# A two-layer graph kernel: bias and output sums taken off accumulating DMAs, the opening rebuilt from row tiles, and a written-out order for opening, loop and end on every engine

## The chip, the cores and the metric

The kernel runs on one core of one Trainium2 chip. The time is that of the device for one execution, in microseconds (us), as the median of the runs; a profile is taken of one further execution. The engines are TensorE (PE, matrix products and transposes), VectorE (DVE), ScalarE (ACT), GpSimd (POOL) and SyncE (SP, which here only issues DMAs). Each executes its own list of instructions in order, and they meet by semaphores.

## The reference

There are 8 batches of 1024 nodes with 256 features, one adjacency matrix `adj` (1024 x 1024, float32) for all of them, and two layers:

```
h  = relu(layernorm(x))
x  = x + dinv[n] * sum_m adj[n, m] * dinv[m] * (h[m] @ weight) + bias       # dinv = rowsum(adj) ** -0.5
h  = relu(layernorm(x)) @ W                                                 # 'g1' in the kernel
e  = leaky_relu(h.a1[n] + h.a2[m]) * adj[n, m]                              # s_col, s2: the two scores
x  = x + elu(softmax(e, over m) @ h + beta * h)
```

## The kernel before

All float32 products are made from float16 halves (a `_hi` part and the rest, `_lo`), three matmuls for one: hi.hi, hi.lo, lo.hi. A batch is 8 row tiles of 128 nodes. The names of the steps, each a small function on its engine:

- Opening: `adj` comes in four DMAs of two row tiles (`cut` 0 to 3). PE turns each row tile through `tr_ps`, ACT and DVE split it (`adjT_hi`, `adjT_lo`). Half of the row sums (`deg`) are taken by ACT, half by DVE; POOL makes `dinv` of all 1024 in one chain once the last is there. Only then can the first batch be normalised, because layer 1 scales `h` by `dinv` (sc1 = rstd * dinv).
- Layer 1 of a batch: `stats_1` (DVE), `rstd_1` and `norm_1` (POOL), `relu_1` and `hi_1` (ACT), `split_1` (POOL), two DMA transposes (SP, `turn_h1`: `h1T_hi`, `h1T_lo`), `project_0` (PE, 4 pieces of 12 matmuls of 128x256), `hi_g0` (ACT), `lo_g0` (DVE), `mix` (PE, 4 pieces j of 48 matmuls with the turned adjacency), and `x1_stats_2` (DVE: `xmid` = mix * dinv_out + xin, and its statistics).
- The bias goes into `xin` by an accumulating DMA that POOL issues (`add_bias`, 2 per batch, 512 KB each).
- Layer 2 up to its scores: `norm_2`, `relu_2`, `hi_2`, `split_2`, two transposes (`turn_h2`), `project_1` (PE, 8 row tiles, two buffers in `hw_ps`), `hi_g1` (ACT), `lo_g1`, `keep_s` (DVE), `spread_s2` (PE, 8 float32 transposes).
- Attention, for each row tile t: `relu` (ACT), `leaky_relu`, `mask_max` (DVE), `exp` (ACT), `add_beta` (DVE), `hi_p` (ACT), `lo_p` (DVE), two transposes (`turn_p`, SP), `attend` (PE, 24 matmuls).
- Output, for each pair of row tiles j: `elu` (ACT), `elu_sums` (DVE, one instruction for each row tile), `add_out` (POOL issues an accumulating DMA of 256 KB, `elu_neg` onto `xmid`), `store` (SP). `xmid` has two buffers, so a batch's `x1_stats_2` waits for the store of the batch two earlier.

The order on each engine is a function `run(b, s, q)`, written out by hand: it holds the steps of three batches around batch b. Opening and end are the same `run` with the steps of missing batches left out (`run(-1)`, `run(0)`, then a loop of two iterations with two `run` each for batches 1 to 4, then `run(5)` to `run(8)`), after a straight opening.

Of the kernel before, what the change touches and what calls it, by code (L numbers as in the profile page):

```python
# [30 lines left out]
def two_layers(nc, x, adj, w0, bias, w1, a, beta, out):  # L31
    with ExitStack() as ctx:
# [38 lines left out]
        bias_rows = sb("bias_rows", [P, C], F32)  # L71
# [11 lines left out]
        dinv_out = sb("dinv_out", [P, NT], F32)  # L83
# [32 lines left out]
        small_loaded = sem("small_loaded")  # L116
        adj_loaded = [sem(f"adj_loaded_{cut}") for cut in range(ADJ_CUTS)]
        x_loaded = [sem(f"x_loaded_{parity}") for parity in range(2)]
        out_added = [sem(f"out_added_{j}") for j in range(PAIRS)]
        out_stored = [[sem(f"out_stored_{parity}_{j}") for j in range(PAIRS)] for parity in range(2)]  # L120
        consts, bias_ready, passed = map(sem, ("consts", "bias_ready", "passed"))
        wa_dot, wa_scaled, w_hi_made, wa_hi_made, w_split = map(sem, ("wa_dot", "wa_scaled", "w_hi_made", "wa_hi_made", "w_split"))
        deg_even, deg_odd, dinv_made = map(sem, ("deg_even", "deg_odd", "dinv_made"))
# [3 lines left out]
        biased = [sem(f"biased_{k}") for k in range(NK)]  # L127
# [14 lines left out]
        elu_exp, elu_relu, elu_sum = map(sem, ("elu_exp", "elu_relu", "elu_sum"))  # L142
# [52 lines left out]
        def _(sp):  # L197
# [15 lines left out]
            def turn_h1(bb, s, q, k):  # L213
# [3 lines left out]
                sp.dma_start_transpose(h1T_hi[:, halves(k), :], hi[:].rearrange("p t c -> p (t c)")).then_inc(h1T_hi_landed[k], 16)  # L217
                wait_first(sp, h1_split, NK * bb + k + 1)
# [748 lines left out]
```

## Time and profile before

| | us |
|---|---|
| median of 3 runs | 548.91 (547.66 to 558.35) |
| the profiled execution's own time | 556.13 |
| span in its profile, first to last instruction | 554.3 |

Sums below are made against the profiled execution. A stage is the stretch from one batch's `spread_s2` to the next batch's. In rows of the trace L12 is a line of the kernel before; `PEld` is the loading of weights, which lies beside the matmuls; SPq and POOLq are the queues that issue DMAs. A line such as `[1.89 <-DMA pT_lo<-score]` says how long the engine had stood idle before the instruction, and what ended that.

### The profile page before, as it was taken

To read this page: it belongs to the slowest core of one execution; us is meant where nothing else is said; L and a number is where in the kernel's file an instruction comes from. 1 tells how busy PE (TensorE), PEld (TensorE's weight loads), DVE (VectorE), ACT (ScalarE), POOL (GpSimd) and SP (SyncE) were. 2 spreads that over 40 slices of the span, in tenths; PEclk is the share of its full clock that TensorE was granted. 3 is DMA by queue.
4 is the path that set the end of the run, shared out by engine and by line. 5 is a ranking of instruction groups with operands and counts; after the bars stand their busy time and mean duration, and the time that the engine had idled before them with its cause. 6 is when DMAs were issued, how large, how long until landed. Compare 5 with 4: busy or idle time off the path is not lost.

```text
span 554.3 us, 11473 instructions
## 1 busy us (share of the span) xinstructions
PE 462.9 (84%) x3968; PEld 398.2 (72%) x3968; DVE 442.1 (80%) x956; ACT 407.2 (73%) x667; POOL 210.0 (38%) x235
## 2 busy tenths in 40 slices
PE   1707958998999879998799989997999899976772
PEld 1606846876888658876688778876888798865561
DVE  3753333898999779988699899988999899889970
ACT  1751353888978778797588898878878896889861
POOL 2050451357325633536234644563355423520010
PEclk9967996998999989999899999999999999998897
DMA  8646464499799996999699999999898999879885
GB/s 285 235 65 88 59 152 58 78 164 207 144 172 184 225 172 132 177 191 192 105 168 193 223 158 172 195 207 172 163 175 166 162 175 151 150 133 191 153 155 131
DMA packets 234953, 89.77 MB, mean 162 GB/s; under 512 B 204432, under 2 KB 229648, under 8 KB 234896
## 3 DMA queue, kind: packets, MB, share of 16 engines
q1 hardware_dynamic: 220864, 71.33, 67.3%
q0 software_dynamic: 13056, 16.78, 19.9%
q10 hardware_dynamic: 976, 0.92, 0.6%
q8 instruction: 34, 0.56, 0.4%
q14 instruction: 23, 0.19, 0.1%
HBM read 13.50 MB, written 8.39 MB: 39 GB/s over the span
## 4 chain that ended last, share of the span: by engine, by line
PE 40%; DVE 16%; DMA 13%; SPq 11%; issue 8%; ACT 7%; POOL 4%; POOLq 0%; DVEq 0%; ACTq 0%
PE mix_ps L596 8%; PE mix_ps L597 8%; PE mix_ps L598 8%; DMA h1T_lo<-h_lo 4%; SPq L236 4%; PE tr_ps L668 4%; PE tr_ps L669 4%; PE tr_ps L672 4%; DVE score L819 3%; DMA out_x<-xmid 3%; DVE elu_neg L843 3%; SPq L234 3%; DMA adj_rows<-in_adj 3%; DVE score L804 2%; ACT p_hi L482 2%
## 5 line engine op out<-in xcount | busy, mean ns | idle before, releaser
L596 PE MATMUL mix_ps<-g_hi,adjT_hi 128*128 128x256 f16 x512 | 139.6, 273 | 0.8 <-DVE g_lo L753 0.8
L598 PE MATMUL mix_ps<-g_hi,adjT_lo 128*128 128x256 f16 x512 | 139.6, 273 | 0.0
L597 PE MATMUL mix_ps<-g_lo,adjT_hi 128*128 128x256 f16 x512 | 139.6, 273 | 0.0
L668 PE MATMUL tr_ps<-g_hi,pT_hi 128*128 128x256 f16 x512 | 118.4, 277 | 12.1 <-DMA pT_hi<-p_hi 11.0
L669 PE MATMUL tr_ps<-g_lo,pT_hi 128*128 128x256 f16 x512 | 118.2, 277 | 0.0
L482 ACT ACTIVATE p_hi<-score 128x1024 f16<-128x1024 f32 x64 | 67.7, 1057 | 38.6 <-DVE score L832 38.5
L819 DVE SCALAR_TENSOR_TENSOR score<-tr_ps,s_col,score 128x1024 f32<-128x1024 f32 x64 | 81.4, 1272 | 0.4 <-ACT score L467 0.3
L824 DVE CUSTOM_DVE_ANT_0 score<-score,adj_rows 128x1024 f32<-128x1024 f32 x64 | 79.3, 1239 | 0.9 <-DVE score L819 0.7
L338 POOL DMA_DIRECT2D xmid<-elu_neg x32 | 28.9, 904 | 130.4 <-DVE elu_neg L843 130.4
L804 DVE TENSOR_TENSOR score<-score,p_hi 128x1024 f16<-128x1024 f32 x64 | 77.6, 1213 | 0.9 <-ACT p_hi L482 0.8
L472 ACT ACTIVATE score<-score,neg_max 128x1024 f32<-128x1024 f32 x64 | 73.3, 1146 | 6.7 <-DVE neg_max L827 6.7
L467 ACT ACTIVATE score<-s_rows,s_col 128x1024 f32<-128x1024 f32 x64 | 72.3, 1148 | 0.6 <-DMA pT_lo<-score 0.6
L672 PE MATMUL tr_ps<-g_hi,pT_lo 128*128 128x256 f16 x512 | 68.1, 277 | 2.1 <-DMA pT_lo<-score 2.1
L668 PEld LDWEIGHTS tr_ps<-g_hi,pT_hi 128*128 128x128 f16 x512 | 51.0, 100 | 21.1 <-issue 9.8
L596 PE MATMUL mix_ps<-w_hi,h1T_hi 128*128 128x256 f16 x128 | 37.7, 294 | 27.1 <-DMA h1T_lo<-h_lo 22.6
L596 PE MATMUL hw_ps<-w_hi,h2T_hi 128*128 128x259 f16 x128 | 36.9, 288 | 25.5 <-DVE g_lo L809 7.9
L672 PEld LDWEIGHTS tr_ps<-g_hi,pT_lo 128*128 128x128 f16 x512 | 50.7, 100 | 9.5 <-DMA pT_lo<-score 3.0
L669 PEld LDWEIGHTS tr_ps<-g_lo,pT_hi 128*128 128x128 f16 x512 | 50.9, 99 | 6.5
L596 PEld LDWEIGHTS mix_ps<-g_hi,adjT_hi 128*128 128x128 f16 x512 | 50.1, 98 | 6.9 <-DVE g_lo L753 1.0
L598 PEld LDWEIGHTS mix_ps<-g_hi,adjT_lo 128*128 128x128 f16 x512 | 50.1, 98 | 5.8
L597 PEld LDWEIGHTS mix_ps<-g_lo,adjT_hi 128*128 128x128 f16 x512 | 50.1, 98 | 5.8
L326 POOL TENSOR_TENSOR h_lo<-h_f,h_hi 128x1024 f16<-128x1024 f32 x16 | 34.4, 2149 | 43.4 <-ACT h_hi L453 43.4
(78 smaller groups left out, 902.0 us busy)
## 6 DMA issues: line engine op xcount, KB each, us to landing
xin<-in_x SPq DMA_DIRECT2D x8, 1024.0 KB, 6.0
xin<-bias_rows POOLq DMA_DIRECT2D x16, 512.0 KB, 7.7
xmid<-elu_neg POOLq DMA_DIRECT2D x32, 256.0 KB, 4.1
out_x<-xmid SPq DMA_DIRECT2D x32, 256.0 KB, 3.9
adj_rows<-in_adj SPq DMA_DIRECT2D x4, 1024.0 KB, 15.1
pT_hi<-p_hi SPq DMA_TRANSPOSE x64, 3.6
pT_lo<-score SPq DMA_TRANSPOSE x64, 3.4
score<-in_L_gnn_weight ACTq DMA_DIRECT2D x1, 256.0 KB, 4.9
```

The costliest lines, as they stand in the source:

```text
L467: act.activation(score[:, t % RING], s2_rows[:], ACT.Relu, bias=s_col[:, s % 2, t, 1:2], scale=4.0).then_inc(relu_made, 1)
L472: act.activation(score[:, t % RING], score[:, t % RING], ACT.Exp, bias=neg_max[:, t:t + 1], scale=SLOPE, accum_out=row_sum[:, s % 2, t:t + ...
L482: act.activation(p_hi[:, t % 2], score[:, t % RING], ACT.Copy).then_inc(p_hi_made, 1)
L596: pe.matmul(dst, left[0], right[0], start=first, stop=False)
L597: pe.matmul(dst, left[0], right[1], start=False, stop=False)
L598: return pe.matmul(dst, left[1], right[0], start=False, stop=last)
L668: pe.matmul(dst, pT_hi[:, r, m], g1_hi[:, s % 2, m], start=m == 0, stop=False)
L669: pe.matmul(dst, pT_hi[:, r, m], g1_lo[:, s % 2, m], start=False, stop=False)
L672: mm = pe.matmul(dst, pT_lo[:, r, m], g1_hi[:, s % 2, m], start=False, stop=m == NT - 1)
L804: dve.tensor_tensor(score[:, r, 0:N // 2].bitcast(F16), score[:, r], p_hi[:, t % 2], ALU.subtract).then_inc(p_split, 1)
L819: dve.scalar_tensor_tensor(score[:, t % RING], s2_ps, s_col[:, s % 2, t, 0:1], score[:, t % RING], ALU.add, ALU.add).then_inc(leaky, 1)
L824: dve.tensor_tensor_reduce(score[:, t % RING], score[:, t % RING], adj_rows[:, t], 1.0, LOWEST, ALU.mult, ALU.max, max5[:, t:t + 1]).then_ ...
```

## The change

1. No accumulating DMA is left. The bias enters as one more matmul at the head of each `mix` accumulation (a constant 128x128 matrix `bias_sum` times `bias_parts`; 8 a batch). `add_out` becomes an addition on POOL, `xmid + elu_neg`, 128x512.
2. `elu_sums` and the update of `xmid` in `x1_stats_2` take two row tiles in one instruction. The scale by `dinv` on the output side moves into the adjacency: each row tile is multiplied by its `dinv` before PE turns it (`scale_adj`, DVE, 8 instructions), so the update's factor is a constant.
3. The first batch is normalised without `dinv`; `hi_g0` and `lo_g0` multiply by it for that batch. `dinv` is made in four pieces, as the cuts come in. `project_0` of the first batch uses `hw_ps` for pieces 2 and 3, and `mix` of it starts when part of `g0` and of the adjacency is there.
4. Opening, loop body and end have separate orders on every engine; `turn_p`, `turn_h1` become separate hi and lo steps, in places lo ahead of hi.

```diff
             def scale_adj(b, s, q, n):
+                dve.wait_ge(dinv_made, n // CUT + 1)
+                dve.tensor_scalar(adj_scaled[:, n % RING], adj_rows[:, n], dinv[:, n:n + 1], None, ALU.mult).then_inc(adj_scaled_made, 1)
...
-                    mm = pe.transpose(tr_ps[:, n % 2, m * P:(m + 1) * P], adj_rows[:, n, m * P:(m + 1) * P], ident[:])
+                    mm = pe.transpose(tr_ps[:, n % 2, m * P:(m + 1) * P], adj_scaled[:, n % RING, m * P:(m + 1) * P], ident[:])
...
             def norm_1(bb, s, q, k):
-                pool.tensor_tensor(sc1[:, t], rs1[:, t], dinv[:, t], ALU.mult).then_inc(sc1_made, 1)
+                if s == 0:
+                    pool.tensor_copy(sc1[:, t], rs1[:, t]).then_inc(sc1_made, 1)
...
-            pool.wait_ge(deg_even, ADJ_CUTS)
-            pool.wait_ge(deg_odd, ADJ_CUTS)
+            def inverse_root(b, s, q, cut):
+                t = slice(cut * CUT, (cut + 1) * CUT)
+                pool.wait_ge(deg_even, cut + 1)
+                pool.wait_ge(deg_odd, cut + 1)
...
             def mix(bb, s, q, j):
+                    pe.matmul(mix_ps[:, j % 2, i * C:(i + 1) * C], bias_sum[:], bias_parts[:], start=True, stop=False)
                     for m in range(NT):
+                        if j == 0 and i == 0 and (m == NT - 2 or s == 0 and m % 2 == 0):
+                            pe.wait_ge(g0_split, PAIRS * bb + m // 2 + 1)
...
             def x1_stats_2(bb, s, q, j):
-                dve.wait_ge(biased[j // 2], 16 * (bb + 1))
-                for i, t in enumerate(tiles):
-                    dve.scalar_tensor_tensor(xmid[:, s % 2, t], mix_ps[:, j % 2, i * C:(i + 1) * C], dinv_out[:, t:t + 1],
-                                             xin[:, s % 2, t], ALU.mult, ALU.add).then_inc(x1_made, 1)
+                dve.scalar_tensor_tensor(xmid[:, s % 2, 2 * j:2 * j + 2].rearrange("p t c -> p (t c)"), mix_ps[:, j % 2],
+                                         1.0 / (ADJ_SCALE * W_SCALE), xin[:, s % 2, 2 * j:2 * j + 2].rearrange("p t c -> p (t c)"),
+                                         ALU.mult, ALU.add).then_inc(x1_made, 1)
...
             def add_out(bb, s, q, j):
-                pool.dma_start(xmid[:, s % 2, 2 * j:2 * j + 2], elu_neg[:, slot:slot + 2],
-                               accum_op=ALU.add).then_inc(out_added[j], 16)
+                pool.tensor_tensor(xmid[:, s % 2, 2 * j:2 * j + 2].rearrange("p t c -> p (t c)"),
+                                   xmid[:, s % 2, 2 * j:2 * j + 2].rearrange("p t c -> p (t c)"),
+                                   elu_neg[:, slot:slot + 2].rearrange("p t c -> p (t c)"), ALU.add).then_inc(out_made, 1)
...
-            def add_bias(bb, s, q, k):
-                pool.dma_start(xin[:, s % 2, rows], bias_rows[:].unsqueeze(1).broadcast_to([P, TK, C]),
-                               accum_op=ALU.add).then_inc(biased[k], 16)
```

What stands in a row on DVE, from its first instruction, is in the kernel before (row sums and halves of the turned adjacency; the first batch's halves come much later):

```order
L730 BN_STATS st1<-xin 128x6 x4
L733 BN_AGGR mv1<-st1 128x2 x4
L730 BN_STATS st1<-xin 128x6 x4
L733 BN_AGGR mv1<-st1 128x2 x4
L743 TENSOR_REDUCE deg<-adj_rows 128x1
L747 SCALAR_TENSOR_TENSOR adjT_lo<-tr_ps,adjT_hi 128x8x128 x2
L743 TENSOR_REDUCE deg<-adj_rows 128x1
```

and after, from row sums on, with the scaled row tiles (in the buffers of `score`) and the first halves `g0_lo` among them:

```order
L1077 TENSOR_SCALAR score<-adj_rows,dinv 128x1024 x2
L1081 SCALAR_TENSOR_TENSOR adjT_lo<-tr_ps,adjT_hi 128x8x128
L1062 BN_STATS st1<-xin 128x6 x4
L1065 BN_AGGR mv1<-st1 128x2 x4
L1077 TENSOR_SCALAR score<-adj_rows,dinv 128x1024
L1081 SCALAR_TENSOR_TENSOR adjT_lo<-tr_ps,adjT_hi 128x8x128
L1124 SCALAR_TENSOR_TENSOR g0_lo<-mix_ps,dinv,g0_hi 128x256 x2
L1077 TENSOR_SCALAR score<-adj_rows,dinv 128x1024
L1124 SCALAR_TENSOR_TENSOR g0_lo<-mix_ps,dinv,g0_hi 128x256 x2
```

Projection of the first batch has moved in among the row tiles of the adjacency, and each row tile has gained an instruction ahead of its transposes.

On POOL, at the head of the loop body before (ISA and REGISTER_ALU rows are waits):

```order
L321 TENSOR_TENSOR h1_lo<-h1_f32,h1_hi 128x1024
L156 ISA
L338 DMA xmid<-elu_neg 128x512
L156 REGISTER_ALU
L338 DMA xmid<-elu_neg 128x512
L156 ISA
L290 TENSOR_SCALAR ve1<-mv1 128x4
```

and after:

```order
L436 TENSOR_TENSOR xmid<-xmid,elu_neg 128x512
L422 ISA
L423 ISA
L424 TENSOR_TENSOR h1_lo<-h1_f32,h1_hi 128x1024
L165 REGISTER_ALU
L436 TENSOR_TENSOR xmid<-xmid,elu_neg 128x512
L165 ISA
L385 TENSOR_SCALAR ve1<-mv1 128x4
```

Each output sum is now work of POOL itself, and the first one stands ahead of the split `h1_lo`.

On SP, the DMA issues near the head of the loop body, before:

```order
L234 DMA_TRANSPOSE pT_hi<-p_hi 128x8x128
L236 DMA_TRANSPOSE pT_lo<-score 128x8x128
L156 REGISTER_ALU
L210 ISA
L210 DMA out_x<-xmid 128x2x256
L210 ISA
L210 DMA out_x<-xmid 128x2x256
```

and after, from the first tile's transposes of batch b:

```order
L249 DMA_TRANSPOSE pT_lo<-score 128x8x128
L243 DMA_TRANSPOSE pT_hi<-p_hi 128x8x128
L165 REGISTER_ALU
L165 ISA
L227 DMA_TRANSPOSE h1T_lo<-h1_lo 128x8x128
L165 REGISTER_ALU
```

The lo transposes now stand ahead of the hi ones there, and the transpose of `h1_lo`, which needs POOL's split, stands ahead of the next tile's.

## Rows read from the trace of the kernel before

**Rows 1.** Page, part 1: busy us, share of the span, instructions.
```profile
PE 462.9 (84%) x3968; PEld 398.2 (72%) x3968; DVE 442.1 (80%) x956; ACT 407.2 (73%) x667; POOL 210.0 (38%) x235
```
**Rows 2.** Windows by stage: busy us and instructions by engine, clock, DMA share, GB/s.
```profile
0.00:95.10 95.10, 55.81 (x400) 46.36 (x401) 41.14 (x102) 39.81 (x64) 27.97 (x48) 0.86 0.59 137
95.10:151.10 56.00, 51.45 (x453) 44.89 (x451) 51.58 (x118) 47.07 (x75) 26.04 (x29) 0.97 0.83 147
...
209.50:272.10 62.60, 55.48 (x490) 47.89 (x489) 54.72 (x123) 49.05 (x82) 28.47 (x32) 0.98 0.98 170
272.10:329.30 57.20, 54.64 (x490) 48.09 (x489) 51.76 (x110) 48.33 (x82) 23.72 (x24) 0.99 0.99 176
...
387.70:444.40 56.70, 54.02 (x490) 47.53 (x489) 52.72 (x116) 48.73 (x82) 26.34 (x28) 1.00 0.95 164
444.40:496.40 52.00, 49.20 (x447) 43.47 (x446) 46.74 (x98) 42.14 (x70) 17.92 (x16) 1.00 0.90 153
496.40:554.30 57.90, 35.39 (x268) 27.52 (x265) 39.67 (x70) 36.90 (x60) 5.22 (x7) 0.84 0.82 159
```
**Rows 3.** Timeline of PE, the first `spread_s2`: start, length, idle before.
```profile
95.17 1.04 PE L657 MATMUL tr_ps<-ident,s_col 128*128 128x128 f32 x8
```
**Rows 4.** Timeline of the opening, several engines.
```profile
7.45 1.41 DVE L730 BATCH_NORM_STATS2 st<-xin 128x6 f32<-128x256 f32 x4 [7.45 <-DMA xin<-in_x]
...
27.66 0.25 POOL L376 TENSOR_SCALAR deg_pos<-deg 128x8 f32<-128x8 f32 x1 [15.25 <-DVE deg L743]
...
44.40 0.37 PE L596 MATMUL mix_ps<-w_hi,h1T_hi 128*128 128x256 f16 x1 [16.81 <-DMA h1T_lo<-h_lo]
...
72.97 0.88 DVE L790 SCALAR_TENSOR_TENSOR xmid<-mix_ps,dinv_out,xin 128x256 f32<-128x256 f32 x2 [3.71 <-PE mix_ps L598]
```
**Rows 5.** Groups by line and shape: busy us, mean ns of one, idle before.
```profile
L743 DVE TENSOR_REDUCE deg<-adj_rows 128x1 f32<-128x1024 f32 x4 | 4.8, 1212 | 0.5 <-DMA adj_rows<-in_adj 0.5
L747 DVE SCALAR_TENSOR_TENSOR adjT_lo<-tr_ps,adjT_hi 128x1024 f16<-128x1024 f32 x8 | 9.8, 1224 | 4.1 <-ACT adjT_hi L410 4.1
L753 DVE SCALAR_TENSOR_TENSOR g_lo<-mix_ps,g_hi 128x512 f16<-128x512 f32 x32 | 21.8, 680 | 14.6 <-ACT g_hi L435 14.6
L326 POOL TENSOR_TENSOR h_lo<-h_f,h_hi 128x1024 f16<-128x1024 f32 x16 | 34.4, 2149 | 43.4 <-ACT h_hi L453 43.4
L843 DVE SCALAR_TENSOR_TENSOR elu_neg<-elu_neg,elu_pos 128x256 f32<-128x256 f32 x64 | 41.8, 687 | 9.7 <-ACT elu_pos L498 9.4
L790 DVE SCALAR_TENSOR_TENSOR xmid<-mix_ps,dinv_out,xin 128x256 f32<-128x256 f32 x64 | 28.0, 478 | 20.7 <-PE mix_ps L598 14.4 <-DMA out_x<-xmid 5.7 <-issue 0.4
```
**Rows 6.** The chain that ended last, two pieces: PE's eight matmuls, a store.
```profile
288.45 0.87 PE tr_ps L672 x8
...
301.12 3.46 DMA out_x<-xmid
```
**Rows 7.** Waits of PE in the loop: total us, times, longest.
```profile
PE hw_ps L596 <- DVE s_col L814: 6.9, 5, 1.4
```
**Rows 8.** DMA issues: KB each, median us from issue to landing.
```profile
xmid<-elu_neg POOLq DMA_DIRECT2D x32, 256.0 KB, 4.1
...
pT_lo<-score SPq DMA_TRANSPOSE x64, 3.4
```
**Rows 9.** Timeline of the loop, DVE and POOL at one time.
```profile
168.69 2.69 DVE L843 SCALAR_TENSOR_TENSOR elu_neg<-elu_neg,elu_pos 128x256 f32<-128x256 f32 x2
...
168.84 2.26 POOL L321 TENSOR_TENSOR h_lo<-h_f,h_hi 128x1024 f16<-128x1024 f32 x1
...
187.77 1.87 POOL L292 TENSOR_TENSOR rs<-ve,neg_half 128x4 f32<-128x4 f32 x1
```
**Rows 10.** Timeline of the end: last transpose, last attention, last output sum.
```profile
538.91 1.32 SPq L236 DMA_TRANSPOSE pT_lo<-score  x1
...
544.93 1.05 PE L672 MATMUL tr_ps<-g_hi,pT_lo 128*128 128x256 f16 x8 [1.89 <-DMA pT_lo<-score]
...
548.38 0.86 POOL L338 DMA_DIRECT2D xmid<-elu_neg  x1 [8.53 <-DVE elu_neg L843]
```

More of the change, by code:

```diff
@@ new lines, in _ @@
+            hi_g0(2, 2, 0, 0)
+            relu(0, 0, 0, 7)
+            hi_p(0, 0, 0, 5)
+            hi_g1(1, 1, 0, 2)
+            hi_g1(1, 1, 0, 3)
+            hi_1(2, 2, 0, 1)
+            exp(0, 0, 0, 6)
+            hi_g1(1, 1, 0, 4)
+            hi_g0(2, 2, 0, 1)
+            hi_g1(1, 1, 0, 5)
+            elu(0, 0, 0, 1)
+            hi_p(0, 0, 0, 6)
+            hi_g1(1, 1, 0, 6)
+            hi_g1(1, 1, 0, 7)
+            batches(act, run)
+            exp(5, 5, 0, 7)
+            hi_g0(7, 7, 0, 2)
@@ L714, in run @@
-                if live(s + 1):
-                    project_1(b + 1, s + 1, q, 6)
-                    project_1(b + 1, s + 1, q, 7)
-            pe.wait_ge(w_split, 3)
-            pe.wait_ge(adjT_lo_made, NT)
-            for j in range(PAIRS):
-                project_0(0, 0, 0, j)
-            iterations(pe, run)
+                project_1(b, s, q, 6)
+                project_1(b, s, q, 7)
+                project_0(b + 1, s + 1, q, 2)
+                project_0(b + 1, s + 1, q, 3)
+                spread_s2(b, s, q)
@@ new lines, in _ @@
+            turn_adj(0, 0, 0, 5)
+            project_0(0, 0, 0, 0)
+            project_0(0, 0, 0, 1)
+            turn_adj(0, 0, 0, 6)
+            project_0(0, 0, 0, 2)
+            project_0(0, 0, 0, 3)
+            mix(0, 0, 0, 0)
+            turn_adj(0, 0, 0, 7)
+            mix(0, 0, 0, 1)
+            mix(0, 0, 0, 2)
+            mix(0, 0, 0, 3)
+            project_1(0, 0, 0, 0)
+            project_0(1, 1, 0, 0)
+            project_1(0, 0, 0, 1)
+            project_0(1, 1, 0, 1)
+            project_1(0, 0, 0, 2)
@@ new lines, in _ @@
+            project_1(0, 0, 0, 3)
+            project_1(0, 0, 0, 4)
+            project_1(0, 0, 0, 5)
+            project_0(1, 1, 0, 2)
+            project_1(0, 0, 0, 6)
+            project_1(0, 0, 0, 7)
+            project_0(1, 1, 0, 3)
+            spread_s2(0, 0, 0)
+            mix(1, 1, 0, 0)
+            mix(1, 1, 0, 1)
+            mix(1, 1, 0, 2)
+            mix(1, 1, 0, 3)
+            attend(0, 0, 0, 0)
+            attend(0, 0, 0, 1)
+            project_0(2, 2, 0, 0)
+            project_1(1, 1, 0, 0)
@@ new lines, in _ @@
+            project_1(1, 1, 0, 1)
+            attend(0, 0, 0, 2)
+            project_1(1, 1, 0, 2)
+            project_1(1, 1, 0, 3)
+            project_0(2, 2, 0, 1)
+            attend(0, 0, 0, 3)
+            project_1(1, 1, 0, 4)
+            project_1(1, 1, 0, 5)
+            attend(0, 0, 0, 4)
+            batches(pe, run)
+            project_1(6, 6, 0, 6)
+            project_1(6, 6, 0, 7)
+            project_0(7, 7, 0, 2)
+            spread_s2(6, 6, 0)
+            project_0(7, 7, 0, 3)
@@ new lines, in _ @@
+            attend(5, 5, 0, 5)
+            mix(7, 7, 0, 0)
+            mix(7, 7, 0, 1)
+            attend(5, 5, 0, 6)
+            attend(5, 5, 0, 7)
+            mix(7, 7, 0, 2)
+            mix(7, 7, 0, 3)
+            attend(6, 6, 0, 0)
+            project_1(7, 7, 0, 0)
+            attend(6, 6, 0, 1)
+            project_1(7, 7, 0, 1)
+            attend(6, 6, 0, 2)
+            project_1(7, 7, 0, 2)
+            project_1(7, 7, 0, 3)
+            attend(6, 6, 0, 3)
+            project_1(7, 7, 0, 4)
@@ new lines, in _ @@
+            project_1(7, 7, 0, 5)
+            attend(6, 6, 0, 4)
+            project_1(7, 7, 0, 6)
+            project_1(7, 7, 0, 7)
+            spread_s2(7, 7, 0)
+            attend(6, 6, 0, 5)
+            attend(6, 6, 0, 6)
+            attend(6, 6, 0, 7)
+            attend(7, 7, 0, 0)
+            attend(7, 7, 0, 1)
+            attend(7, 7, 0, 2)
+            attend(7, 7, 0, 3)
+            attend(7, 7, 0, 4)
+            attend(7, 7, 0, 5)
+            attend(7, 7, 0, 6)
+            attend(7, 7, 0, 7)
```

1228 lines of the change are left out of this document (820 added, 408 removed).

## The prediction

> **What bounds the kernel now.** I read the page's first part, then busy time by stage, because the average mixes stages with different limits. The average says PE 84% and DVE 80% [rows 1]. By stage there are four regimes [rows 2]. The opening, up to the first `spread_s2` at 95.1 [rows 3], has PE busy for 55.8 of 95.1. Then comes a first stage of 56.0 with little attention in it. From 151.1 to 444.4 lie five full stages, 293.3 in all; one took 62.6, the other four 57.7 on average. In the two ordinary ones of which the rows stand here, PE is busy for 54.6 and 54.0 and DVE for 51.8 and 52.7, some 52.3, so both are near their limit. Stage 444.4 to 496.4 has no next batch to project, and the end from 496.4 takes 57.9 with PE busy for 35.4.
>
> In the opening the timeline shows a line of waits: DVE starts at 7.45, POOL stands idle for 15.25 until the last row sum and starts `dinv` at 27.66, PE stands idle for 16.81 and projects from 44.40, and the last piece of `mix` releases DVE at 72.97 [rows 4]. From there 22.2 pass to `spread_s2` [rows 3].
>
> In the loop, eight matmuls take 0.87 back to back, 0.109 each [rows 6]. A stage has 480 of them and eight float32 transposes of 1.04 together [rows 3]: 52.3 + 1.04 = 53.4. So a stage is 4.3 above PE's own work. In the chain that ended last, what comes between PE's stretches is DVE and POOL work, and one store of 3.46 that the update of `xmid` waited for [rows 6]. PE also waits up to 1.4 for DVE between pairs of `project_1` [rows 7].
>
> **The opening.** Removed: the single chain behind the last row sum, and the two bias DMAs. Added on DVE: eight scaled row tiles, and halves of `g0` instead of pairs. What ends last is then DVE's list ahead of the last `g0_lo` of the first batch. Its terms: three groups of four statistics at 1.41 [rows 4], 4.2; four row sums at 1.21, 4.8; five `adjT_lo` at 1.22, 6.1 [rows 5]; eight halves of `g0`, four times the 0.68 of a whole [rows 5], 2.7, and 0.3 for the cut; aggregates, the weights' rest and the bias split, some 2. No row shows the scaling. The nearest row by size is the row sum over the same 128x1024, 1.21; I take 1.2, so 9.6 for eight. The bounds are 0.68, the half-wide row, and 2.15, POOL's pass over as many elements [rows 5]: 5.4 to 17.2. Sum 29.7 from 7.45, so 37.2 without idle. To that come two waits for a piece of `dinv` and two collisions with POOL's split of 2.15 (below), 4 to 7 together; I take 5.3. The last half is there at 42.5.
>
> PE has by then projected (48 matmuls) and run through the first row tile of `mix` as far as the halves reach. The rest of the piece is a tile of 25 matmuls, 2.7, so the first piece ends near 45.5. Three pieces of 50 follow, 16.4, and eight transposes, 1.1: `mix` ends at 63, against 72.97. The 22.2 after it stay: the chain from the last statistics to the last `h2T` is not shortened, and the weights of the scores, which DVE now makes there, lie beside those DMAs. If that cover is gone they cost about 2 (an estimate from four products of a few tenths each). Gain 10, with bounds of 2 (scaling at 2.15) and 15 (scaling at 0.68, little idle).
>
> **The first stage** (56.0) keeps its chain and has the same merges as the loop: gain 1.5, bounds -1 and 4.
>
> **The loop.** Each stage gets eight bias matmuls: 8 x 0.109 = +0.9 on PE, on the path wherever PE does not wait. PE's work is then 54.3. DVE loses half of its instructions for `elu_sums` and the update. Eight at 0.687 become four at about 0.68, the duration of a 512-wide row: -2.8. Eight at 0.478, that is 3.8, become four at 0.68: -1.1 [rows 5]. But the 0.687 is a mean over a few very long ones: two of them took 2.69 while POOL's split of 2.26 ran beside them [rows 9]. That loss moves to other instructions rather than going, so I count 1.5 of the 3.9 as saved. The output sum's DMA goes: it took 4.1 from issue to landing [rows 8], and takes 1.07 as an addition (half of POOL's 2.15 for 1024 columns [rows 5]). The store comes 3.0 earlier, and with it the update of `xmid` in the chain [rows 6]. The transposes then share the DMA engines with less; I count nothing for that, and it bounds the gain from the other side.
>
> From below: 54.3 and one wait of 1.4 that the order cannot hide, since pieces 5 and 6 of `project_1` have nothing between them on PE: 55.7. From above: 57.7 + 0.9 - 3.0 = 55.6. To both I add 0.7 for POOL's additions: four a stage at 1.07, of which a part stops DVE, where DVE is not always what is waited for. So 56.3 a stage, 281.5 for five, against 293.3: gain 11.8. Bounds: 55.0 (PE never waits but for 0.7) and 58.6 (57.7 + 0.9, nothing hidden gained): 18.3 and 0.3.
>
> On those additions a rule speaks against this change. Two DVE sums took 2.69 where their row's mean gives 1.37, and the split of POOL that began 0.15 after them ran for 2.26: DVE was held until it was through [rows 5, 9]. The Trainium skill's page "SBUF — State Buffer", section "Who interferes with whom", says that a DVE instruction with two SBUF inputs and a GpSimd instruction that reads SBUF lock each other out, and that the loser waits for the whole instruction. The trace agrees with it. By the rule at its worst every addition would stop DVE for 1.07, 4.3 a stage.
>
> **Stage 444.4 to 496.4:** the same terms at a lower weight, gain 0.5.
>
> **The end.** The last `pT_lo` was issued at 538.91 and its matmuls began at 544.93, 6.0 later, where 3.4 is the median [rows 8, 10]; an accumulating DMA and the stores lay beside it. That is 2.6. After the last attention (545.98) come 8.3 to the end. Up to 548.38 it is ACT and DVE, which stay. Then a DMA with 4.1 to landing becomes an addition of 1.07 plus hand-over [rows 8, 10]: 2.6. The rest of the end is a chain over eight row tiles between DVE and ACT, with the same instructions. Gain 5.2, bounds 2 and 8.
>
> **Sum.** -10 - 1.5 - 11.8 - 0.5 - 5.2 = -29, so 527 against the profiled 556.1. That execution was 7.2 above the median. 4.9 of it lies in the stage of 62.6, which the 56.3 has already replaced; the other 2.3 I take off: **525**, against 548.9 a change of -4.3%.
>
> **Rivals.**
> - *The loop does not move.* The accumulating DMAs were hidden behind PE's `mix` (the chain shows a store, once a stage, not the sum), and PE's 0.9 is paid. For: DVE's busy share stays. Against: a stage is 4.3 above PE's own work, and the chain that fills it runs over that store. Stages of 58.6: 525 + 5 x 2.3 = 536.5.
> - *PE becomes the bound all through the loop, and the opening runs near its lower end.* For: removing the DMAs shortens several waits at once, and the order was written anew. Against: two engines within 4% of each other. 525 - 5 x 1.3 - 5 = 513.
> - *The opening does not gain.* SP's transposes of `h1` are issued while 5 MB of `adj` and `x` lie ahead of them on the same queue, and in the trace PE's projection was released by such a transpose [rows 4]. If they land as late as before, 535.
> - *Slower: POOL's additions lock DVE in the loop.* Place: after each `elu_sums`. Price: 4.3 on DVE, 52.3 + 4.3 = 56.6, and the DVE instructions that come first stop POOL's norm chain in turn (1.87 for an instruction [rows 9] of four elements a row). `h1T_lo`, which needs POOL's split, now stands on SP ahead of the next tile's transposes, so PE's attention waits behind it. 57.7 + 0.9 + 4.3 = 62.9 a stage, 525 + 5 x 6.6 = 558. It decides from a stage of 61.1 on, where the other gains are used up. For: the row of 2.69. Against: after two of the four sums the next DVE instruction reads PSUM. By the rule of the Trainium skill's page above, taken alone, this would be the case to expect.
>
> **Chances.** Forecast 0.50; loop unmoved 0.20; PE-bound 0.20; opening without gain 0.05; slower 0.05. The range leaves out the slower case and the outer part of the others: the loop's and the opening's bounds give 508 at the low end and 541 at the high end. A difference of 2% is about what a measurement of this kernel can tell from none, that is 537.9. Below it lie nearly all of the forecast and of the PE-bound case and half of the unmoved loop: faster 0.82, same 0.13, slower 0.05.
>
> **What the changed profile would show.** First `spread_s2` near 85 and PE's first `mix` near 38 to 40, not 51; stages of 56.3 with DVE's idle time before the update gone; the last `spread_s2` to the end near 52.7; no software queue in the table of DMA queues. Wrong would be: DVE instructions with two SBUF inputs of 2 and more beside the new POOL additions, stages above 58.6, or a first `mix` that waits for scaled row tiles. PE's granted clock is 0.86 over the opening [rows 2], a mixture of its two levels of 1.2 and 2.4 GHz; if the new opening's shorter pieces keep PE at the lower level for longer, the 16.4 for three pieces grows, up to twice.

## Result and the profile after

The changed kernel takes 533.7 us (median of 10 runs, 531.7 to 534.4); the kernel before takes 554.2 over ten runs (547.7 to 567.4), of which the three known before the prediction had given 548.9. The ratio is 0.9675, 95% interval 0.9638 to 0.9712, over fast runs alone, without the kernel before's slowest: faster by 3.25%. The forecast was 525.0 (-4.3%), the range 508 to 541. The profiled execution took 532.9, its span 531.1.

Windows by stage of the changed kernel, from each `spread_s2` to the next; columns as in [rows 2]:

```profile
0.00:80.40 80.40, 52.48 (x408) 45.23 (x409) 48.98 (x111) 40.24 (x68) 32.09 (x58) 0.92 0.51 143
80.40:133.19 52.79, 48.97 (x426) 41.89 (x425) 50.15 (x106) 44.74 (x71) 22.86 (x23) 0.97 0.66 120
133.19:190.53 57.34, 54.61 (x499) 48.48 (x498) 53.75 (x107) 48.96 (x82) 28.38 (x26) 1.00 0.80 148
190.53:249.30 58.77, 54.76 (x498) 48.40 (x497) 54.57 (x109) 47.85 (x80) 27.89 (x26) 1.00 0.80 145
249.30:308.90 59.60, 55.16 (x499) 48.13 (x498) 54.59 (x109) 50.07 (x83) 27.62 (x26) 1.00 0.74 143
308.90:366.31 57.41, 54.72 (x498) 48.42 (x497) 54.48 (x109) 48.88 (x82) 28.18 (x26) 1.00 0.77 147
366.31:422.40 56.09, 53.41 (x487) 47.20 (x485) 52.37 (x106) 48.25 (x81) 28.80 (x26) 1.00 0.76 137
422.40:477.81 55.41, 52.36 (x462) 45.84 (x461) 45.42 (x90) 42.19 (x70) 17.11 (x14) 0.97 0.62 110
477.81:531.10 53.29, 34.29 (x272) 27.39 (x272) 40.36 (x66) 38.11 (x60) 12.54 (x7) 0.90 0.66 139
```

Two edges of [rows 2] were misplaced. The second `spread_s2` of the kernel before starts at 147.41, not 151.1, so that it has two long stages, not one; the last starts at 495.65, not 496.4. The timeline row of the second, and windows with the right edges:

```profile
147.41 1.04 PE L657 MATMUL tr_ps<-ident,s_col 128*128 128x128 f32 x8
```
```profile
95.17:147.41 52.24, 47.69 (x419) 41.42 (x418) 47.96 (x108) 43.59 (x71) 23.72 (x25) 0.97 0.83 147
147.41:209.31 61.90, 56.02 (x490) 48.20 (x489) 53.99 (x119) 49.49 (x83) 27.35 (x29) 0.97 1.03 180
209.31:271.86 62.55, 55.43 (x490) 47.84 (x489) 54.67 (x123) 48.99 (x82) 28.38 (x32) 0.98 0.98 170
271.86:329.15 57.29, 54.73 (x489) 48.18 (x489) 51.85 (x110) 48.42 (x82) 23.72 (x24) 0.99 0.98 175
...
444.22:495.65 51.43, 48.63 (x442) 42.90 (x441) 46.92 (x98) 41.57 (x69) 17.35 (x16) 1.00 0.90 154
495.65:554.30 58.65, 36.14 (x272) 28.27 (x272) 39.67 (x70) 37.65 (x60) 5.97 (x7) 0.85 0.81 157
```

By these edges the time came from here (us, profile to profile):

| stretch | before | after | change | forecast |
|---|---|---|---|---|
| opening | 95.2 | 80.4 | -14.8 | -10 |
| first stage | 52.2 | 52.8 | +0.6 | -1.5 |
| five loop stages | 296.8 | 289.2 | -7.6 | -11.8 |
| last stage | 51.4 | 55.4 | +4.0 | -0.5 |
| end | 58.7 | 53.3 | -5.4 | -5.2 |

In order the five loop stages took 61.9, 62.6, 57.3, 58.4 and 56.7 before and take 57.3, 58.8, 59.6, 57.4 and 56.1 now. The ordinary ones hardly moved; the first two, which were long, fell by 4.6 and 3.8, and the third got 2.3 longer. The share of DVE in the page's chain that ended last went from 16% to 36%:

```profile
DVE 36%; PE 27%; issue 13%; ACT 12%; POOL 6%; DMA 5%; POOLq 0%; ACTq 0%; DVEq 0%; SPq 0%
```

VectorE's busy time in the five stages did not fall, though it has 45 instructions less: 266.4 before, 269.8 now. Its groups there, of the kernel before and then of the changed one (busy, mean ns, idle before):

```profile
L824 DVE CUSTOM_DVE_ANT_0 score<-score,adj_rows 128x1024 f32<-128x1024 f32 x40 | 48.7, 1218 | 0.8 <-DVE score L819 0.7
L804 DVE TENSOR_TENSOR score<-score,p_hi 128x1024 f16<-128x1024 f32 x40 | 48.4, 1211 | 0.3 <-ACT p_hi L482 0.3
L843 DVE SCALAR_TENSOR_TENSOR elu_neg<-elu_neg,elu_pos 128x256 f32<-128x256 f32 x40 | 31.2, 813 | 0.5 <-ACT elu_pos L498 0.3
...
L832 DVE SCALAR_TENSOR_TENSOR score<-beta_ident,row_sum,score 128x128 f32<-128x128 f32 x40 | 13.5, 336 | 0.4 <-ACT score L472 0.4
```
```profile
L1151 DVE TENSOR_TENSOR score<-score,p_hi 128x1024 f16<-128x1024 f32 x40 | 53.7, 1342 | 3.6 <-ACT p_hi L621 3.5
L1171 DVE CUSTOM_DVE_ANT_0 score<-score,adj_rows 128x1024 f32<-128x1024 f32 x40 | 53.1, 1328 | 0.8 <-DVE score L1166 0.7
...
L1181 DVE SCALAR_TENSOR_TENSOR score<-beta_ident,row_sum,score 128x128 f32<-128x128 f32 x40 | 28.1, 702 | 1.5 <-ACT score L611 1.1
...
L1192 DVE SCALAR_TENSOR_TENSOR elu_neg<-elu_neg,elu_pos 128x512 f32<-128x512 f32 x20 | 13.6, 681 | 0.0
```

`elu_sums` lost 17.6, more than its merge can save, and `add_beta` (L1181), `lo_p` (L1151) and `mask_max` (L1171) gained 24 although nothing in them was changed. The timelines of POOL and of DVE at one place show why:

```profile
144.35 2.08 POOL L436 TENSOR_TENSOR xmid<-xmid,elu_neg 128x512 f32<-128x512 f32 x1 [4.71 <-DVE elu_neg L1192]
147.87 2.84 POOL L424 TENSOR_TENSOR h_lo<-h_f,h_hi 128x1024 f16<-128x1024 f32 x1 [1.43 <-ACT h_hi L560]
```
```profile
145.41 2.10 DVE L1151 TENSOR_TENSOR score<-score,p_hi 128x1024 f16<-128x1024 f32 x1
...
148.83 2.03 DVE L1181 SCALAR_TENSOR_TENSOR score<-beta_ident,row_sum,score 128x128 f32<-128x128 f32 x1
```

`lo_p`, 1.21 when nothing hinders it, goes on until 1.08 after POOL's addition has ended; `add_beta`, 0.34 alone, ends with the split. I added up what every two-source DVE instruction in the five stages took beyond its unhindered time (0.34, 1.20, 1.22, and 0.42 or 0.68 for `elu_sums`), by the POOL instruction that it overlapped most. Before: 15.5, all in `elu_sums`, all beside the split of line 321. After: 24.4, of which 5.8 beside additions and 18.5 beside splits.

### The profile page after: what moved, and what is told of

It reads as the page before. It is cut to its first block, busy times and chain, and to the rows that moved or that the text cites. A ratio compares the mean times of both kernels' runs of the same rounds, so it can differ in the third digit from the quotient of the medians.

```text
span 531.1 us, 11614 instructions
## 1 busy us (share of the span) xinstructions
PE 460.8 (87%) x4032; PEld 401.0 (76%) x4032; DVE 454.7 (86%) x905; ACT 409.3 (77%) x671; POOL 225.5 (42%) x232
## 4 chain that ended last, share of the span: by engine, by line
DVE 36%; PE 27%; issue 13%; ACT 12%; POOL 6%; DMA 5%; POOLq 0%; ACTq 0%; DVEq 0%; SPq 0%
DVE score L1166 8%; DVE score L1171 8%; PE mix_ps L854 4%; PE mix_ps L856 4%; PE mix_ps L855 4%; DVE score L1151 4%; DVE score L1181 3%; ACT score L606 3%; ACT score L611 3%; PE hw_ps L854 2%; ACT h_f L584 2%; DVE st L1062 2%; PE tr_ps L937 2%; PE hw_ps L856 2%; PE tr_ps L938 2%
## 5 line engine op out<-in xcount | busy, mean ns | idle before, releaser
L436 POOL TENSOR_TENSOR xmid<-xmid,elu_neg 128x512 f32<-128x512 f32 x32 | 53.9, 1684 | 160.3 <-DVE elu_neg L1192 159.9
L1151 DVE TENSOR_TENSOR score<-score,p_hi 128x1024 f16<-128x1024 f32 x64 | 83.6, 1306 | 4.9 <-ACT p_hi L621 4.7
L1171 DVE CUSTOM_DVE_ANT_0 score<-score,adj_rows 128x1024 f32<-128x1024 f32 x64 | 84.5, 1320 | 0.9 <-DVE score L1166 0.7
L941 PE MATMUL tr_ps<-g_hi,pT_lo 128*128 128x256 f16 x512 | 66.4, 273 | 3.5 <-DMA pT_lo<-score 3.4
L584 ACT ACTIVATE h_f<-xmid,sh,sc 128x256 f32<-128x256 f32 x64 | 33.2, 589 | 33.5 <-POOL sh L415 33.5
L424 POOL TENSOR_TENSOR h_lo<-h_f,h_hi 128x1024 f16<-128x1024 f32 x16 | 39.9, 2495 | 17.7 <-ACT h_hi L560 17.7
```

Of the source, the lines that this page charges most:

```text
L941: mm = pe.matmul(dst, pT_lo[:, r, m], g1_hi[:, s % 2, m], start=False, stop=m == NT - 1)
L1151: dve.tensor_tensor(score[:, r, 0:N // 2].bitcast(F16), score[:, r], p_hi[:, t % 2], ALU.subtract).then_inc(p_split, 1)
L1171: dve.tensor_tensor_reduce(score[:, t % RING], score[:, t % RING], adj_rows[:, t], 1.0, LOWEST, ALU.mult, ALU.max, max5[:, t:t + 1]).then_ ...
```

## Experiments

Times are medians; unless said otherwise a kernel is the changed one with one edit, to be read against its 533.7. The stages are those of the profiled runs, from `spread_s2` to `spread_s2`.

**What sets the loop stage: additions, splits or PE.** Three kernels leave something out.

```diff
-                pool.tensor_tensor(xmid[:, s % 2, 2 * j:2 * j + 2].rearrange("p t c -> p (t c)"),
...
+                pool.tensor_tensor(xmid[:, s % 2, 2 * j, 0:2], xmid[:, s % 2, 2 * j, 0:2],
+                                   elu_neg[:, slot, 0:2], ALU.add).then_inc(out_made, 1)
```


> The 32 output additions on POOL are cut from 512 columns to 2 (the rest of the sum is left out); the order and every semaphore stay. Theory PORT (the loop is now set by VectorE's list, and the additions make VectorE's two-source instructions wait): in the five loop stages these instructions took 24.4 us more than their unhindered time, 5.8 of it beside additions, 18.5 beside POOL's h_lo splits; so about 1.2 us a stage comes back, with the end some 7 us in all, 527 us, and add_beta's mean falls from 702 to about 590 ns. Rival PE (the loop is set by PE's list, 54.5 of 57.8 us busy in a stage): stages stay, only the last addition's 1.3 us goes, 532. Rival ORDER (the loop is set by waits between the lists, norm_2 late for relu_2): stages stay within 0.3, 532.

Measured 533.7 (532.6 to 533.9), stages of 57.3, 61.3, 57.3, 57.5 and 56.0. PORT failed in its own form: the additions are free. Its groups show that the waiting is not: `add_beta` rose from 702 to 827 ns, and the same sum of waits is 23.4 for 24.4, now all beside splits.

```profile
L1150 DVE TENSOR_TENSOR score<-score,p_hi 128x1024 f16<-128x1024 f32 x40 | 48.4, 1211 | 3.3 <-ACT p_hi L620 3.2
L1180 DVE SCALAR_TENSOR_TENSOR score<-beta_ident,row_sum,score 128x128 f32<-128x128 f32 x40 | 33.1, 827 | 1.4 <-ACT score L610 1.1
```

```diff
-                pool.tensor_tensor(h2_lo[:], h2_f32[:], h2_hi[:], ALU.subtract).then_inc(h2_split, 1)
+                pool.tensor_tensor(h2_lo[:, 0, 0:2], h2_f32[:, 0, 0:2], h2_hi[:, 0, 0:2], ALU.subtract).then_inc(h2_split, 1)
```
(the same for `split_1`, with the additions cut as above)

> Additions as in the run before, and POOL's h_lo splits too are cut to 2 columns (most of the low parts stays zero, so their products add nothing; all matmuls and transposes still run). Theory PORT: the 4.9 us a stage of waiting in VectorE's two-source instructions go, until PE's own 54.5 us bind: stages of 54.6 to 55.5 instead of 57.8, and in the opening two splits of 2.1 us leave the chain: 510 to 515 us. Rival PE: stages 57 to 57.8, only the opening and the last addition gain: 526 to 529. Rival ORDER: as PE, except that POOL's small steps come sooner and relu_2 waits less: 522 to 526, with VectorE's busy time per stage down and PE's idle time as before.

Measured 520.4: 13.3 come back. Ordinary stages fall to 55.4 to 55.9, with DVE busy for 49 and PE, unchanged at 54.4, now the bound; one window:

```profile
131.15:186.59 55.44, 54.43 (x498) 48.54 (x497) 49.18 (x107) 48.81 (x82) 15.39 (x26) 1.00 0.76 153
```

So the splits, which were in both kernels, cost up to 1.9 a stage, and PE's list stands that much behind DVE's. This run takes away two things at once, DVE's waits beside a split and the split's own 2.1 ahead of its transpose; the shorter splits below tell them apart. The total missed PORT's 510 to 515 because one stage stayed at 60.3 (see the jump, below).

```diff
-                    pe.matmul(mix_ps[:, j % 2, i * C:(i + 1) * C], bias_sum[:], bias_parts[:], start=True, stop=False)
```


> The 64 matmuls that bring the bias into the mix are left out (the bias and the constant beside it are missing from the result). Theory PORT: PE has some 3 us of slack in a loop stage, so the 0.9 us a stage were hidden there; only the opening's mix (0.9 to 1.7) and some of the stage of 55.4 gain: 531 to 533. Rival PE: 0.9 us a stage in eight batches, 526. Rival ORDER: 532.

Measured 533.5: PE is not what sets the stage. In this window PE is 0.7 less busy than in the changed kernel's 57.41, and the stage is as long. (The profiled execution, 536.3, was the slowest of its four, and its first three loop stages took 59.0 to 61.0.)

```profile
316.04:373.46 57.42, 54.05 (x490) 47.50 (x489) 54.51 (x109) 48.91 (x82) 28.19 (x26) 1.00 0.73 147
```

**The output sum, both ways.** Back to the accumulating DMA in the changed kernel, and as a POOL addition alone in the kernel before:

```diff
-                                   elu_neg[:, slot:slot + 2].rearrange("p t c -> p (t c)"), ALU.add).then_inc(out_made, 1)
+                pool.dma_start(xmid[:, s % 2, 2 * j:2 * j + 2], elu_neg[:, slot:slot + 2],
+                               accum_op=ALU.add).then_inc(out_added[j], 16)
```


> The output sum goes back to an accumulating DMA on POOL's queue, all else as in the changed kernel. Theory PORT: the additions' 1.2 us a stage of VectorE's waiting go and POOL is freer; the end gets its two DMA latencies back (+2): 528. Rival QUEUE (the accumulating DMAs were what the loop paid for before: a store landed in 3.9 instead of 2.4 us, DMA share 1.00 instead of 0.77): loop stages of 58.5 or more and the end +2: 539 to 542.

```diff
-                pool.dma_start(xmid[:, s % 2, 2 * j:2 * j + 2], elu_neg[:, slot:slot + 2],
-                               accum_op=ALU.add).then_inc(out_added[j], 16)
+                pool.tensor_tensor(xmid[:, s % 2, 2 * j:2 * j + 2].rearrange("p t c -> p (t c)"),
...
+                                   elu_neg[:, slot:slot + 2].rearrange("p t c -> p (t c)"), ALU.add).then_inc(out_added[j], 1)
```


> The kernel before, with one part of the change alone: its output sum as an addition on POOL instead of an accumulating DMA; its order, its bias and all else stay. In the changed kernel the way back to the DMA cost 10.7 us. Theory SUM (the accumulating DMA holds up SyncE's queue, since a store stands in it ahead of the next transposes and waits for the DMA to land; that needs no new order): some 10 us come back here too, 543. Rival ORDER (the 10.7 us are there only because the new order of SyncE's queue counts on a quick sum): 550 to 556. Rival PORT of the prediction (the additions make VectorE wait, 4.3 us a stage): 575.

Measured 544.5 and 544.0: 10.7 lost by the one, 9.7 won by the other against 553.6 beside it (ratio 0.980, interval 0.9718 to 0.9882). So this one part is worth some 10 us in either order, and PORT's 528 and 575 are far off. With the sum back on the DMA the changed kernel's five stages take 296.7, as long as the 296.8 of the kernel before: by these profiles the other parts of the change gave nothing there without it. What the bias gave alone was tried in no run. The second kernel's five stages take 290.7 for 296.8 and its end 55.3 for 58.7. Two of its windows, which answer to the long stage of 61.90 and to the ordinary one of 57.29:

```profile
145.18:202.93 57.75, 54.21 (x490) 47.46 (x489) 53.35 (x118) 48.94 (x82) 28.99 (x29) 1.00 0.91 166
...
263.56:320.83 57.27, 54.08 (x490) 47.44 (x489) 51.90 (x109) 49.26 (x83) 27.37 (x27) 1.00 0.87 162
```

The gain lies in the two long stages and at the end, not in the ordinary stage. In the first long one PE's waits for `h1T_lo` to land fell from 3.2 to 0.9, and PE was busy for 1.8 less at a granted clock of 1.00 instead of 0.97. A store lands in 2.5 instead of 3.9.

SUM and QUEUE can be told apart by SyncE's own waits in the five stages (total us, times, longest). First those of the changed kernel with the DMA sum that name the sum, then that of the changed kernel:

```profile
SPq L167 <- DMA xmid<-elu_neg: 18.3, 4, 4.6
...
SPq L215 <- DMA xmid<-elu_neg: 5.6, 2, 4.3
```
```profile
SPq L166 <- POOL xmid L436: 8.1, 4, 2.1
```

In the new order SyncE stood 23.9 waiting for the DMA's sum to land and 8.1 for POOL's, while a store landed in 2.5 and 2.4: that is SUM. In the order before, its waits show none for the sum, with the DMA or with POOL; what fell there is the store's landing and the DMA share of the five stages, from 0.99 to 0.88: that is QUEUE. How much of the 10 us each explains was not measured.

**The addition on VectorE.**

```diff
+                rows = xmid[:, s % 2, 2 * j:2 * j + 2].rearrange("p t c -> p (t c)")
+                wait_first(dve, elu_sum, PAIRS * bb + j + 1)
+                dve.tensor_tensor(rows, rows, part, ALU.add).then_inc(out_made, 1)
```


> The changed kernel with its output addition on VectorE, right behind the elu sum that it needs, instead of POOL: 4 more instructions of 0.68 us and 4 short stalls a stage, 3.2 us more on VectorE's list, and no additions on POOL. Theory LIST (a stage of 57.3 is set by VectorE's list of 54 us with its waits for the splits, and the additions on POOL cost nothing): 2.5 to 3.2 us a stage in seven stages, less 0.7 at the end: 550 to 555. Rival PE (PE's list sets the stage): 534 to 537.

Measured 545.1: LIST in direction, below its price, since DVE's busy time grew by 2 a stage (53.75 to 55.81 in the first), not 3.2. Work on DVE's list counts; on POOL the same work is free.

**The merged elu sums, apart again.**

```diff
+                for i in range(2):
+                    dve.wait_ge(elu_relu, NT * bb + 2 * j + i + 1)
+                    last = dve.scalar_tensor_tensor(elu_neg[:, slot + i], elu_neg[:, slot + i], 1.0, elu_pos[:, i],
+                                                    ALU.min, ALU.add)
```


> The changed kernel with each elu sum on VectorE taken apart again into two instructions of 256 columns (unhindered 0.42 us each, against 0.68 for the pair). The prediction put the merge at 2.8 us a stage, from the mean of 687 ns that held waits for POOL's port. Theory WAITS MOVE (the waiting part of that mean is not removed with the instruction: the next two-source instruction waits in its place): 0.16 us a pair, 0.65 a stage on VectorE's list, 4 to 5 us in all: 537 to 539. Rival of the record (the whole 2.8 a stage are the merge's): 550 or more. Rival NOTHING (the stage is not set by VectorE): 533 to 535.

Measured 535.5 (534.3 to 538.6): the merge is worth 1.8, between WAITS MOVE and NOTHING and at the edge of what the runs tell from none; in the profile the five stages are no longer, 288.8 for 289.2. The record's 2.8 a stage is excluded. The two instructions of a pair take 417 ns each and overlap in part, so that DVE is busy with them for 15.0 where the merged ones took 13.6, 0.3 a stage:

```profile
L1192 DVE SCALAR_TENSOR_TENSOR elu_neg<-elu_neg,elu_pos 128x256 f32<-128x256 f32 x40 | 15.0, 417 | 0.0
```

**The opening.** The first batch's normalisation behind the degrees again:

```diff
                 if s == 0:
+                    pool.wait_ge(dinv_made, ADJ_CUTS)
                     pool.tensor_copy(sc1[:, t], rs1[:, t]).then_inc(sc1_made, 1)
...
             degree(0, 0, 0, 0)
-            relu_1(0, 0, 0, 0)
-            hi_1(0, 0, 0, 0)
             degree(0, 0, 0, 1)
```


> The changed kernel with the first batch's normalisation back behind the degrees: POOL's norm_1 of batch 0 waits for all four cuts of dinv, and ScalarE's relu_1 and hi_1 of batch 0 stand behind its degrees. The multiplication by dinv stays where the change put it. Theory EARLY (the first projection at 33.3 hangs on h1 being ready before the adjacency): dinv is whole near 30, so h1 comes some 12 us later, its four transposes land near 40 and the first projection starts near 40 instead of 33: first spread_s2 at 86 to 87, 539 to 541. Rival LIST (VectorE's list of adjacency work sets the opening; it runs on while h1 is late): at most 1.5 us, 534 to 535.

Measured 540.5; the first projection starts at 39.2 and the first `spread_s2` at 88.9, 2 later than EARLY said. EARLY holds. It is 8.5 of the opening's 14.8 by this pair of profiles; the medians differ by 6.7, and the other kernels here with the changed opening reach `spread_s2` at 79.6 to 82.6.

**Shorter splits.**

```diff
+                pool.tensor_tensor(lo_[:, 0:HALF], rows_[:, 0:HALF], hi_[:, 0:HALF], ALU.subtract)
+                pool.tensor_tensor(lo_[:, HALF:], rows_[:, HALF:], hi_[:, HALF:], ALU.subtract).then_inc(h1_split, 1)
```


> The changed kernel with each h_lo split on POOL cut into two instructions of 512 columns. Theory PORT (a two-source VectorE instruction that starts beside a split waits until that POOL instruction ends, 18.5 us in the five loop stages): a wait is at most half as long, and a split's half fits beside a one-source instruction of 1.28 us, so 4 to 8 us come back, 526 to 530, with add_beta's mean below 600 ns. Rival TURNS (POOL and VectorE then take turns, and both halves are waited for): add_beta and lo_p as long in sum as before and h_lo later: 533 to 537.

> The changed kernel with each h_lo split on POOL cut into four instructions of 256 columns and each output addition into two. Cutting the splits in halves gave 530.3 for 533.7. Theory PORT (a VectorE instruction waits for the POOL instruction that runs, so shorter ones cost it less): another 2 to 4 us, 526 to 529, add_beta's mean below 500 ns. Rival TURNS (VectorE's wait and POOL's then add up over more changes of turn, and h_lo lands later): 530 to 536.

Measured 530.3 with halves and 532.5 with quarters (and additions in halves). `add_beta` fell to 540 and 459 ns. Ordinary stages, 57.3 and 57.4 in the changed kernel, take 56.3 to 56.6 with halves and 56.6 to 57.0 with quarters. PORT holds for the first cut; at the second `add_beta` still gains but the stage does not, which is TURNS: the sum of DVE's waits fell from 24.4 to 16 and then 12, but a split takes 2.3 whole, 2.8 in halves and 3.2 in quarters from its start to its end. With halves the split takes longer and the stage is shorter all the same, so that this gain, 0.7 to 1.1, comes from the waits.

**The jump.** In every run of the changed kernel so far the second loop stage is long, and PE stands idle once for 2.4 to 5.2 at its end for nothing that the profile shows. The kernel before has the same loop and the same idle time in its stage of 62.55. PE's waits of that kind in the stage with the jump, of the kernel before and of the changed one:

```profile
PE mix_ps L596 <- issue: 2.9, 1, 2.9
```
```profile
PE hw_ps L854 <- issue: 2.4, 1, 2.4
```

```diff
-            with eng.Fori(0, 2) as q:
-                run(q * 2 + 1, 1, q)
-                run(q * 2 + 2, 2, q)
-            run(5, 5, 0)
+            for b in range(1, 6):
+                run(b, b, 0)
```


> The changed kernel with the loop of two passes over two stages written out as five stages; orders and work unchanged. In every run so far the second loop stage, which ends in the jump back, is 1.5 to 6 us longer than the others, and PE stands idle once for 2.4 to 5.5 us there for nothing that the profile shows. Theory JUMP (PE's next instructions are late after the jump): that stage comes down to 57.3, 3 to 4 us less: 529 to 531. Rival LATE CODE (code that runs for the first time is late wherever it stands): later stages get the same idle time and the run is equal or longer, 533 to 540.

Measured 526.6, better than JUMP asked. Of the 7.1 the profiles place 4.5 in the five stages (284.7 for 289.2), where PE has no such idle time any more and the stage after the jump, which had been long too, is as short as the others. The last two stretches gained another 3.8, and the opening and first stage lost 2.8; whether these come from the loop was not taken apart. Writing the loop out also takes the register arithmetic out of its waits; at most 0.3 a stage, by the ordinary ones. Four stages are alike now:

```profile
136.03:193.18 57.15, 54.58 (x499) 48.46 (x498) 53.64 (x107) 48.95 (x82) 29.13 (x26) 1.00 0.76 148
193.18:250.33 57.15, 54.58 (x498) 48.49 (x497) 54.22 (x109) 48.94 (x82) 28.74 (x26) 1.00 0.75 148
```

**Both together.**

> The changed kernel with the five stages written out (526.6) and the h_lo splits in halves (530.3 against 533.7). Theory SEPARATE (the jump and the port waits are two costs): 526.6 less 3 to 4, 522 to 524. Rival SAME SLACK (both are paid where the lists wait for each other, so only the larger shows): 525.5 to 528.

Measured 518.3 (517.8 to 520.4; ratio to before 0.9357, interval 0.9309 to 0.9405), the fastest of all, under both expectations. The loop explains most of it: with halves alone one stage of 61.8, the one with the jump, ate part of their gain (five stages 285.7 for 289.2); without the jump all five gain (278.5 for 284.7). Another 2.4 lies in the opening (79.8 for 82.2), which varies by that much among these kernels.

```profile
133.41:189.21 55.80, 54.57 (x498) 48.46 (x497) 51.35 (x106) 48.72 (x82) 30.24 (x30) 1.00 0.78 151
...
301.70:357.41 55.71, 54.55 (x498) 48.44 (x497) 51.79 (x107) 48.75 (x82) 31.18 (x30) 1.00 0.79 152
```

## Why the prediction was right in direction and 9 us too low

Of the 8.7, 5.8 lie in the terms (29.0 counted, 23.2 came) and 2.3 in the step from the profiled execution to the median: that rested on three runs, 548.9, where ten give 554.2, 1.9 below that execution. The range held, but its ends of 508 and 541 do not follow from the bounds named for them: those of the loop and the opening give 513.5 and 544.5.

**The opening: right, and too small.** Timeline rows of the changed kernel, PE and then DVE:

```profile
39.26 0.27 PE L899 MATMUL mix_ps<-bias_parts,bias_sum 128*128 128x256 f16 x1
```
```profile
44.92 0.69 DVE L1136 SCALAR_TENSOR_TENSOR xmid<-mix_ps,xin 128x512 f32<-128x512 f32 x1 [2.58 <-PE mix_ps L856]
...
62.16 0.69 DVE L1136 SCALAR_TENSOR_TENSOR xmid<-mix_ps,xin 128x512 f32<-128x512 f32 x1 [2.37 <-PE mix_ps L856]
```

The first `mix` starts at 39.26 (38 to 40 was said), its first piece is out at 44.9 (45.5) and the last at 62.2 (63); a scaled row tile took 1.06 (1.2 was taken). The step that failed is "the 22.2 after it stay": it is 18.2. The last `h2T_lo` landed in 3.1 instead of 4.8, and from there to `spread_s2` went 5.4 instead of 7.7, where PE's clock was higher (last section). Nobody had counted on either, and no run takes them apart: this part of the gain is luck.

**The loop: the mis-sized term.** 7.6 came for 11.8, and from other terms than those counted.
- "+0.9 on PE, on the path wherever PE does not wait": hidden, 0 by the run without bias matmuls.
- The merges, "1.5 of the 3.9 as saved": the larger of them gave 1.8 in all, some 0.3 a stage. The text named the reason, waits that move, and still counted too much of the mean that held them. The 1.5 stands in neither of the two sums for a loop stage; the first stage took it as its gain, and got 0.6 longer.
- "The store comes 3.0 earlier, and with it the update of `xmid`": this step failed, and its size was to be seen. In [rows 5] the update waits for stores for 5.7 in the whole run, 1.1 a stage, so 15 could not come from there. With the sum moved in the kernel before, it still waits 5.1 (row below). The move gave 9.7 in all, 6.1 of it in the five stages, in the long ones rather than in each, and by other waits: `h1T_lo`, PE's clock, SyncE's queue (experiments).
- "0.7 for POOL's additions": 0. They take 1.68 on average, 1.26 unhindered, not 1.07, and DVE's waits beside them would otherwise be had beside the splits.
- "From below", PE's 54.3 and a wait, 55.7: DVE's list with its waits stands ahead of PE's. With the waits gone the stage is 55.4 to 55.9.
- The misplaced edge put the average of four stages at 57.7 and left one long stage; the sum took it as gone, while 4.0 of long stage remained and went with the jump (58.8 and 59.6 against 57.2 each).

```profile
L791 DVE SCALAR_TENSOR_TENSOR xmid<-mix_ps,dinv_out,xin 128x256 f32<-128x256 f32 x40 | 17.5, 478 | 5.6 <-DMA out_x<-xmid 5.1 <-issue 0.3
```

**The rivals.** "The loop does not move" is what the ordinary stages did, but for the long ones. PE-bound is what the loop comes near without port waits, not with them. The slower case fell with the sum's move in the kernel before, 9.7 faster where that case asked for a loss. Its rule, from the Trainium skill's page "SBUF — State Buffer", section "Who interferes with whom", does hold for a single pair: the loser waits for the whole instruction, 2.03 for an `add_beta` of 0.34. What does not follow is a price per addition, 4.3 a stage: with every addition cut, the sum of waits fell by 1.0 in five stages. Two signs that the prediction had named for being wrong did come up, a `lo_p` of 2.10 beside an addition and stages above 58.6; the first costs nothing, and the second is the jump and what follows it.

**The end.** It took 5.4 less where 5.2 was counted, but not by the terms counted. From the last `pT_lo` issue to the end it took 13.3 instead of 15.4, where 2.6 for the landing and 2.6 for the sum were counted. The sum gave 2.0 of it, the landing nothing: issue to matmul is again 6.0 (517.79 to 523.74), since PE had waited for ACT's `elu` ahead of the last two tiles and came to the last `pT_lo` part without a further wait. The other 3.3 came earlier, in the chain over the row tiles that was taken as unchanged; that the number fits is luck. Ahead of the end the last stage got 4.0 longer: in it PE waited 2.3 for DVE's `g_lo` until 466.0 and ran at the lower clock from 466.3 to 469.7. The unrolled kernel took 53.0 and 51.9 for the two, 5.2 less than the kernel before. The timeline of PE:

```profile
517.91 0.40 PE L937 MATMUL tr_ps<-g_hi,pT_hi 128*128 128x256 f16 x1 [2.40 <-ACT elu_pos L634]
...
523.74 1.04 PE L941 MATMUL tr_ps<-g_hi,pT_lo 128*128 128x256 f16 x8
```

## What to carry to other kernels

A mean duration that holds waits for a shared resource is no price of the instruction: take the shortest ones as the price, and expect the waiting to move to whatever comes next. Before costing a wait, cut the suspect out and see whether the stage shortens; here the additions under suspicion cost nothing and the older splits up to 1.9 a stage. Before counting on a wait, read how long it is: an earlier store cannot give more than the update waits for it. Mark stage edges by the same instruction in both traces, and ask of a stage that is longer than its like what it does that the others don't: here it was the loop's jump, worth 4.5 in five stages.

## What the runs showed of the hardware

- The jump back in a hardware loop left PE idle for 2.4 to 5.2, once a run; without it the five stages were 4.5 shorter. The Trainium skill's page "Runtime: NRT & Kernel Launch", section "Instruction fetch mechanics", says that a taken branch outside the current window of instruction pages must wait for the target page; the run without the jump agrees, though no row shows what PE waited for.
- After the opening's `mix`, PE of the kernel before stood idle for 4.57 until 83.19, then ran at the lower level (1.2 GHz) until 92.4, with another 1.57 of idle time in between; the changed kernel's, after 4.11 of idle time until 66.23, ran at it only from 67.0 to 70.4 and was back at the upper one (2.4 GHz). Two windows of the projections ahead of `spread_s2`, of before and then of after:

```profile
87.50:92.40 4.90, 4.88 (x23) 3.43 (x24) 0.92 (x3) 0.77 (x2) 0.00 (x0) 0.50 0.29 64
```
```profile
75.00:80.40 5.40, 5.35 (x48) 4.65 (x49) 2.38 (x8) 2.02 (x5) 0.00 (x0) 1.00 0.54 181
```
- POOL is held too: its `mr` of four elements a row (line 413) takes 0.20 alone and averages 1.42 in the loop; five of the ten there take 2.2, from inside one `lo_p` of DVE to the end of the `mask_max` behind it.
